# Projecting queries and keys one round earlier, with the transfer queue reordered and constants on ScalarE's queue

### Which function is being tuned?

```python
# layer 0 (q = x, k = v = ctx)
qh, kh, vh = heads(q @ Wq.T + bq), heads(k @ Wk.T + bk), heads(v @ Wv.T + bv)
attn = einsum('bhqd,bhkd->bhqk', qh, kh) / sqrt(8)
attn = where(mask[:, None, None, :] == 0, -1e9, attn)
out = einsum('bhqk,bhkd->bhqd', softmax(attn), vh)
x = layernorm(out @ Wo.T + bo + q) * ln_gamma + ln_beta
# layer 1 (x_tokens = x)
q = heads(rmsnorm(x_tokens, gamma_q) @ Wq.T)
k, v = heads(rmsnorm(ctx) @ Wk.T), heads(rmsnorm(ctx) @ Wv.T)
w = square(relu(einsum('bhqd,bhkd->bhqk', q, k) / sqrt(8)))
w = where(abs(ctx_pos - idx[:, :, None]) <= 1, w, 0)
out = einsum('bhqk,bhkd->bhqd', w / maximum(w.sum(-1), 1e-6), v)
return x_tokens + out @ Wo.T
```

### Which lines change?

Group g (from 2 on) is projected in slots 8g-24 and 8g-23, a round earlier, and its parts are written from there on. Its stacks are read in slots 8g-16 (`qst`) and 8g-15 (`kst`), as soon as their buffers are free. Group 1 is projected a slot earlier. For groups 0 and 1 the key projection goes to the bank `ps_tok` and so doesn't wait for the query's; `c0` moves to `ps_s`. Loads are spread over other slots, and the twelve constant-row transfers, `wrest`, `rows_bc` and `gb` are issued by ScalarE before its first computation. The mask is loaded first.

```diff
     def prep_slot(g):
-        return (-16, -11)[g] if g < 2 else 8 * g - 16
+        return (-16, -12)[g] if g < 2 else 8 * g - 24
...
@@ sync
+            sp.dma_start(mask_ld[:, :], mask).then_inc(mask_in, 16)
             sp.dma_start(wqk[:, :, :], w_qk).then_inc(wqk_in, 16)
             load_x(0)
-            sp.dma_start(mask_ld[:, :], mask).then_inc(mask_in, 16)
...
-            sp.dma_start(wrest[:, :, :], w_rest).then_inc(wrest_in, 16)
-            sp.wait_ge(ones_ok, 1)
-            constant_rows(0)
...
             def step(n):
                 G, u = n // 8, n % 8
                 for g in range(NG):
                     at = n - prep_slot(g)
+                    if at == 8 and g >= 2:
+                        read_q(g)
+                    if at == 9 and g >= 2:
+                        read_k(g)
+                        mask_rows(g)
                     if at == 0:
                         sp.wait_ge(q_hi, g + 1)
                         write_q(g, 0)
                     if at == 1:
                         sp.wait_ge(q_mid, g + 1)
                         write_q(g, 1)
-                    if at == 2:
                         sp.wait_ge(q_lo, g + 1)
                         write_q(g, 2)
+                    if at == 2:
+                        sp.wait_ge(k_hi, g + 1)
+                        write_k(g, 0)
+                    if at == 3:
+                        sp.wait_ge(k_mid, g + 1)
+                        write_k(g, 1)
                         if g < 2:
                             read_q(g)
-                    if at == 3:
-                        sp.wait_ge(k_hi, g + 1)
-                        write_k(g, 0)
-                        if g >= 2:
-                            mask_rows(g)
-                    if at == 4:
-                        sp.wait_ge(k_mid, g + 1)
-                        write_k(g, 1)
-                        if g >= 2:
-                            read_q(g)
-                    if at == 5:
                         sp.wait_ge(k_lo, g + 1)
                         write_k(g, 2)
...
                         if g < 2:
+                            mask_rows(g)
                             read_k(g)
-                    if at == 6 and g >= 2:
-                        read_k(g)
-                if n == -10:
...
-                    constant_rows(1)
-                    constant_rows(2)
...
+                for g in range(2, NG):
+                    if n == 8 * g - 31:
+                        load_x(g)
+                    if n == 8 * g - 27:
+                        load_c(g)
+                        load_keep(g)
...
@@ tensor
             def project_k(g):
                 pe.wait_ge(c_in[g % 3], 16 * (g // 3 + 1))
-                pe.wait_ge(q_r, g + 1)
-                nc.tensor.matmul(ps_prep[:, :], wqk[:, 1, :], cT[g % 3][:, :], start=True, stop=True).then_inc(k_ps, 1)
+                if g >= 2:
+                    pe.wait_ge(q_r, g + 1)
+                else:
+                    need(pe, k_f, g)
+                k_bank = ps_tok if g < 2 else ps_prep
+                nc.tensor.matmul(k_bank[:, :], wqk[:, 1, :], cT[g % 3][:, :], start=True, stop=True).then_inc(k_ps, 1)
...
@@ scalar
                 act.dma_start(cols[:, :], cols_in).then_inc(vec_in, 16)
+            act.wait_ge(ones_ok, 1)
+            for p in range(3):
+                for at in (0, HALF):
+                    act.dma_start(qst[p][at + MASK_ROW:at + MASK_ROW + 1, :, :],
+                                  ones[0:1, None, :].to_broadcast([1, T, GT])).then_inc(ones_in, 16)
+                    act.dma_start(kst[p][at + M_ROW:at + M_ROW + 2, :, :],
+                                  ones[0:2, None, :].to_broadcast([2, T, GT])).then_inc(ones_in, 16)
+            act.dma_start(wrest[:, :, :], w_rest).then_inc(wrest_in, 16)
+            act.dma_start(rows_bc[:, :, :].rearrange("p a n -> p (a n)"),
+                          rows_in.rearrange("(b a) n -> b (a n)", b=1).to_broadcast([P, 3 * P])).then_inc(rows_loaded, 16)
...
```

More of the change, by code:

```diff
@@ L46, in xattn_kernel @@
     FLOOR_SCALE = DEN_EPS * HD
-    FIRST, LAST = -16, 8 * NG + 19
+    FIRST, LAST = -16, 8 * NG + 20
     assert S == P and D == P and B % GROUP == 0 and NG >= 4
     def prep_slot(g):
-        return (-16, -11)[g] if g < 2 else 8 * g - 16
+        return (-16, -12)[g] if g < 2 else 8 * g - 24
     es = ExitStack()
@@ L287, in mask_rows @@
                                  flat_of(mrow_scr, g)[:, None, :].to_broadcast([1, T, GT])).then_inc(k_st[g % 3], 16)
[L289 to L295, removed]
             def max_rows(j):
@@ L321, in _ @@
             load_keep(1)
[L322 to L326, removed]
             def step(n):
@@ L337, in step @@
                         write_q(g, 1)
-                    if at == 2:
                         sp.wait_ge(q_lo, g + 1)
                         write_q(g, 2)
+                    if at == 2:
[4 more added lines that the diff above has]
+                        write_k(g, 1)
                         if g < 2:
                             read_q(g)
-                    if at == 3:
-                        sp.wait_ge(k_hi, g + 1)
-                        write_k(g, 0)
-                        if g >= 2:
-                            mask_rows(g)
-                    if at == 4:
-                        sp.wait_ge(k_mid, g + 1)
-                        write_k(g, 1)
-                        if g >= 2:
-                            read_q(g)
-                    if at == 5:
                         sp.wait_ge(k_lo, g + 1)
                         write_k(g, 2)
+                        if g == 0:
+                            sp.wait_ge(mrow_wr, 16)
                         if g < 2:
+                            mask_rows(g)
                             read_k(g)
-                    if at == 6 and g >= 2:
-                        read_k(g)
-                if n == -10:
[L361 to L366, removed]
-                    constant_rows(1)
-                    constant_rows(2)
-                    load_x(2)
-                    load_c(2)
-                    load_keep(2)
+                if n == -12:
+                    sp.wait_ge(idx32_ok, 1)
+                    sp.dma_start(idx_scr, idx32[:, :]).then_inc(idx_wr, 16)
+                for g in range(2, NG):
[4 more added lines that the diff above has]
+                        load_keep(g)
                 if u == 0 or u == 4:
@@ L375, in step @@
                         max_rows(j)
[L376 to L392, removed]
+                if u == 5 and is_group(G + 2):
+                    load_cg(G + 2)
+                if u == 6 and is_group(G):
+                    load_xres(G)
+                if u == 2 and is_group(G - 1):
+                    if G == 1:
+                        sp.wait_ge(idx_wr, 16)
+                    load_idx(G - 1)
+                if u == 3 and is_group(G - 3):
+                    sp.wait_ge(out_ok, G - 2)
+                    sp.dma_start(rows_of(out, G - 3), outg[(G - 3) % 2][:, :, :]).then_inc(out_stored[(G - 3) % 2], 16)
             for n in range(FIRST, LAST):
@@ L587, in project_q @@
                 pe.wait_ge(x_in[g % 2], 16 * (g // 2 + 1))
-                need(pe, k_f, g)
+                need(pe, q_r, g)
                 need(pe, q1_ok, G - 1)
@@ L600, in project_v @@
                     pe.wait_ge(wt_ok, 1)
-                pe.wait_ge(k_f, min(G + 3, NG))
+                pe.wait_ge(k_f, min(G + 4, NG))
                 need(pe, q1_ok, G - 1)
@@ L625, in values @@
                     need(pe, y_ok, g)
-                    if g == 0:
-                        pe.wait_ge(c0_ok, 1)
                 else:
@@ L674, in select_k @@
                     need(pe, out_ok, g)
+                    if g == 0:
+                        pe.wait_ge(c0_ok, 1)
                 else:
@@ L691, in step @@
                 scores_qk(n + 2 * LEAD)
-                if n == -10:
+                if n == -9:
                     pe.wait_ge(bv_ok, 1)
                     pe.wait_ge(wt_ok, 1)
-                    nc.tensor.matmul(ps_tok[:, 0:P], bv_rep[:, :], woT, start=True, stop=True).then_inc(c0_ps, 1)
+                    nc.tensor.matmul(ps_s[:, 0:P], bv_rep[:, :], woT, start=True, stop=True).then_inc(c0_ps, 1)
                 for g in range(NG):
@@ L766, in _ @@
                 act.dma_start(cols[:, :], cols_in).then_inc(vec_in, 16)
+            act.wait_ge(ones_ok, 1)
[8 more added lines that the diff above has]
+                          rows_in.rearrange("(b a) n -> b (a n)", b=1).to_broadcast([P, 3 * P])).then_inc(rows_loaded, 16)
+            with nc.allow_non_contiguous_dma("two numbers a partition, once"):
+                act.dma_start(gb[:, :], rows_in[1:3, :].rearrange("a p -> p a")).then_inc(gb_in, 16)
             act.wait_ge(vec_in, 16)
@@ L781, in step @@
                 exps(n)
-                if n == -9:
+                if n == -10:
                     act.wait_ge(wrest_in, 16)
@@ L786, in step @@
```

(9 more changed lines are left out.)

### What did one profiled run look like?

One profiled execution on the slowest core, in us unless ns is written; L12 is line 12 of the kernel. 1 busy time (PEld: TensorE's weight loads), 2 busy tenths in 40 slices (PEclk: granted clock), 3 DMA queues, 4 the chain that ended last, 5 costly groups with the idle time before them and its releaser, 6 DMA issues.

```text
span 459.2 us, 7708 instructions
## 1 busy us (share of the span) xinstructions
PE 247.1 (54%) x2978; PEld 190.3 (41%) x2978; DVE 192.0 (42%) x316; ACT 155.4 (34%) x308; POOL 149.5 (33%) x227
## 2 busy tenths in 40 slices
PE   3300360771097309850987078806881788788453
PEld 0100230450066206640676047704770577678443
DVE  1100350432054406660486037623762386376552
ACT  2200220462055504550356025713461247362200
POOL 2700300130014401661155306450636026446632
PEclk9999999985578657995799669976996699899797
DMA  5314412161106110611062106210421020200000
GB/s 162 113 47 135 118 68 65 41 167 51 62 26 181 56 66 23 184 57 65 13 197 74 59 21 190 83 56 25 138 76 60 9 61 3 65 9 26 0 23 23
DMA packets 28752, 33.27 MB, mean 72 GB/s; under 512 B 3420, under 2 KB 25004, under 8 KB 27180
## 3 DMA queue, kind: packets, MB, share of 16 engines
q1 hardware_dynamic: 28572, 32.79, 23.2%
q10 hardware_dynamic: 144, 0.00, 0.0%
HBM read 23.96 MB, written 8.41 MB: 70 GB/s over the span
## 4 chain that ended last, share of the span: by engine, by line
PE 30%; issue 24%; DMA 20%; SPq 12%; POOL 6%; ACT 4%; DVE 4%; POOLq 0%; ACTq 0%; DVEq 0%
DMA qst<-mTs 10%; PE ps_tok L636 7%; DMA k_scr<-k 6%; PE ps_prep L616 3%; SPq L304 3%; PE ps_s L661 3%; PE ps_prep L591 3%; DMA kst<-k_scr 2%; PE ps_b L551 2%; SPq L292 2%; SPq L279 2%; PE ps_l L661 2%; PE ps_a L570 2%; PE ps_s L654 2%; PE ps_prep L605 2%
## 5 line engine op out<-in xcount | busy, mean ns | idle before, releaser
L893 DVE TENSOR_REDUCE negm<-ps_a 128x8 f32<-128x1024 f32 x64 | 78.2, 1222 | 163.8 <-PE ps_a L570 163.8
L777 ACT ACTIVATE probs<-ps_b 128x1024 f32<-128x1024 f32 x64 | 65.3, 1021 | 83.7 <-PE ps_b L551 83.7
L570 PE MATMUL ps_a<-kst,qst 49*128 49x128 bf16 x512 | 29.3, 242 | 119.2 <-issue 70.5
L570 PEld LDWEIGHTS ps_a<-kst,qst 49*128 49x128 bf16 x512 | 19.3, 106 | 124.5 <-issue 85.9
L427 POOL TENSOR_TENSOR q<-rq,q 128x512 bf16<-128x512 f32 x8 | 9.3, 1158 | 131.7 <-ACT q L797 131.4
L551 PE MATMUL ps_b<-qst,kst 51*128 51x128 bf16 x512 | 27.2, 230 | 32.0 <-DMA qst<-mTs 30.0
L636 PE MATMUL ps_tok<-probs,vpad 128*32 128x128 f32 x1024 | 39.6, 319 | 3.3 <-DVE y L980 3.2
L636 PEld LDWEIGHTS ps_tok<-probs,vpad 128*32 128x32 f32 x1024 | 33.8, 130 | 13.7 <-issue 12.4
L793 ACT ACTIVATE q<-ps_prep,cols 128x512 bf16<-128x512 f32 x8 | 5.5, 685 | 82.9 <-PE ps_prep L591 82.9
L551 PEld LDWEIGHTS ps_b<-qst,kst 51*128 51x128 bf16 x512 | 15.5, 98 | 42.9 <-DMA qst<-mTs 31.3
L661 PE MATMUL ps_l<-kv,onehot 128*128 128x128 f32 x192 | 29.0, 290 | 6.9 <-DVE prod L927 6.0
(11 more groups left out here) (96 smaller groups left out, 469.1 us busy)
## 6 DMA issues: line engine op xcount, KB each, us to landing
q_scr<-q SPq DMA_DIRECT2D x24, 128.0 KB, 1.9
qst<-q_scr SPq DMA_DIRECT2D x16, 192.0 KB
k_scr<-k SPq DMA_DIRECT2D x24, 128.0 KB, 5.0
kst<-k_scr SPq DMA_DIRECT2D x16, 192.0 KB
xT<-in_xT_dram SPq DMA_DIRECT2D x8, 256.0 KB, 3.3
cT<-in_ctxT_dram SPq DMA_DIRECT2D x8, 256.0 KB, 3.8
qst<-q_scr SPq DMA_DIRECT2D x16, 128.0 KB
kst<-k_scr SPq DMA_DIRECT2D x16, 128.0 KB
```

The lines of the kernel that those rows point to most:

```text
L570: last = nc.tensor.matmul(ps_a[:, 512 * e + (t % 4) * P:512 * e + (t % 4 + 1) * P], qst[p][rows, t, at:at + S], kst[p][rows, t, at:at + S] ...
L777: act.activation(probs[b % 3][:, 1024 * c:1024 * (c + 1)], ps_b[:, :], ACT.Exp, scale=SCALE).then_inc(exp_ok, 1)
L893: nc.vector.tensor_reduce(negm[j % 2][:, b % 2, :, 4 * c:4 * c + 4], ps_a[:, :].rearrange("p (e t k) -> p e t k", e=2, t=4), AX.X, ALU.max ...
```

### What were the times without the change?

| | before |
|---|---|
| median of 3 runs | 461.32 us (458.88 to 462.62) |
| profiled execution | 461.37 us, span 459.2 us |
| TensorE matmul busy | 247.1 us (54%) |
| VectorE busy | 192.0 us (42%) |
| ScalarE busy | 155.4 us (34%) |
| GpSimd busy | 149.5 us (33%) |
| DMA | 33.27 MB, mean 72 GB/s over the span |

### Faster or slower?

New time over old: 0.8003, so faster.

The kernel after takes 368.83 us (median of 4 runs, 368.36 to 369.84) against 461.31 us before: a ratio of 0.8003, 95% interval 0.7965 to 0.8041. The forecast was 359 us. Profiled spans: 459.2 and 366.4 us.

A forecast was written before the change was run, and what follows sets the result against it. No engine was taken to bound the loop: every engine stands still once a round of eight slots, waiting for the next group's key rows. 461 less 84 (holes) less 18 (prologue) gave 359 us, range 341 to 384.

The forecast's parts named there:

- The main cause: Rounds of groups 2 to 7: first scores wait about 14 us for late key reads; reading seven or eight slots ahead closes this.
- The term of 84 us for the holes: Rounds of groups 2 to 7: the 14 us hole before each group's first scores recurs six times, about 84 us saved.
- the key reads need under 15 us: Reads before each group's first scores: the transfer needs under 15 us, so a lead near 30 us should close the holes.
- The step that failed: Prologue: constant rows hold SyncE's queue and delay group 1's projection; early constants and early reads should save about 18 us.
- The term left to cancel: Rounds: higher clock for matmuls behind closed holes, against slot 0's maxima row transfers queued behind query reads; taken to cancel.
- Slower: In-order queue: two groups' reads and writes delay the maxima's rows by more than the hole each round; about 470 us, chance 0.02.

### Why was the prediction right in kind and too low by 10 us?

**The main cause holds.** In the kernel before, each of the groups 2 to 7 read its stacks of queries and keys back from DRAM at the last moment, and the first scores waited about 14 us for them, six times, 83.7 us in all. Issuing the reads a round earlier removed those waits: the rounds fell from 275.6 to 181.7 us in sum. With the projections, writes and reads of these groups put back to their old slots, and the rest of the change kept, the kernel took 462.6 us in one run (the kernel before took 464.8 on the same chip), and the six waits were back, 88.0 us in all. The term of 84 us for the holes was right.

**What the hole is made of was read too shallowly.** The forecast said that the key reads need under 15 us, from their first issue to the first scores. That was only the end of a longer transfer. Query and key reads share a queue, and from the first query read to the scores it is 29.9 us. With early projections and only the reads in their old slots, the key reads followed the query reads 4.6 us sooner and the kernel still took 452.9 us; with all writes put ahead of the reads, but no lead, it took 452.5 us, and the waiting went to the row maxima's transfers queued behind. What makes the reads long is their shape: while they drain, the DMA share is 0.19 of 16 engines, and with their rows ordered so that eight engines take part (share 0.48) the pair took 20.8 us, and the old kernel, without any lead, 380.1 us. By the length of the pair some 30 us of lead are needed, and after the change the first query read is issued 32.9 us ahead of the scores; no run tried a lead in between.

**The step that failed is the prologue.** The prologue, up to slot 0 where the six rounds begin, was to save about 18 us, since the constant rows left SyncE's queue and the reads came earlier. It saved 0.4 us: slot 0 starts at 83.5 us instead of 83.9. The constant rows had not been the limit. They took SyncE from 37.05 to 48.95 us, and group 1's query reads followed at 50.86. Without them those reads are issued at 49.41 us, hardly sooner: the first query part that they read is written at 37.59 us, right behind group 0's key reads, and takes 11.8 us to land. Two pairs of reads stand in front of slot 0, and in each the key reads wait for the write of the last key part, which took 10.8 and 11.3 us to land behind the query reads. With that write put ahead, slot 0 came 6.2 us sooner (362.7 us); with the rows of each read ordered so that eight DMA engines take part, it came 24 us sooner (343.8 us). That order alone, in the old kernel with the constant rows still in SyncE's queue, brought slot 0 forward by 25 us.

**The term left to cancel did not cancel.** The forecast set the faster clock behind closed holes against transfers of the row maxima delayed by the query reads. The rounds gained 93.9 us, 10 more than the holes, and TensorE's busy time in them fell by 8.5 us. Its granted clock fell to 0.50 (1.2 GHz) while it stood idle in a hole, and the query projection behind one took 2.07 us and the product of probabilities and values 3.64; in the same round after, at a granted 1.00 (2.4 GHz), they took 1.12 and 1.95. The delay of the row maxima did not come: in the rounds that wait fell from 15.0 to 7.5 us, and a new wait for GpSimd of 5.4 us took most of this back. So 84 was 94, and 18 was 0.4; the end, from slot 48 on, cost 1.5 us more. The error of 10 us is 18 missing less 10 unforeseen, and a little more at the end. That 359 came as near to 368.8 is in part luck: a term set to nothing made up for about half of one that failed.

**Slower did not happen.** Reads and writes of two groups in one in-order queue were said to be able to delay the transfers of the row maxima by more than a hole. With the lead they don't. Without it, and with both reads issued ahead of these transfers, they did, by about as much as a hole: the waits for them in the six rounds came to 91.4 us, against 15.0 in the kernel before. But those holes were then gone, and the kernel took 452.5 us, less than the kernel before (464.8 on the same chip).

### What carries over to other kernels?

Measure a late transfer from the first one that shares its queue, not from its own issue: 29.9 us here, not 14.5. That length is an estimate of the lead that it needs, and in the one run that reordered the queue without the lead the wait only got another name. Then ask why it is so long: where the DMA share is a few sixteenths while everything waits, look at the outermost sizes of the transfer's two sides. Here an order of rows with the larger size outermost gained 85 us on the old kernel by itself (380.1 against 465.2 us on the same chip, 25 us of it in the prologue), nearly as much as the whole change.

### What did the runs show of the hardware?

- Key reads with outermost sizes of 3, 2 and 8 kept three of 16 DMA engines busy in the mean of 12 us (share 0.19, 64 GB/s), and two in the 2 us from 214 us on (0.12); with 8 outermost in all of them and the same bytes it was nearly eight (0.48, 131 GB/s).
- A write of 128 KB issued behind such reads landed after 10.8 us in the prologue of the kernel after; with the rows of the reads reordered the same write landed after 5.6 us. The median of the query parts' writes was 1.9 us in the kernel before, 10.8 us in the kernel after and 4.4 us in that one with the rows reordered. So reads on few engines hold up the writes behind them too; in the rounds the lead hides it.
